# Sums of squares as products with a two-column block of ones, and a new order of the steps, in a fused convolution, attention and expert kernel

## The chip, the cores and the metric

The kernel runs on one core of one Trainium2 chip. The metric is device time in microseconds (us) of one execution. All data are float32.

## What is computed

The reference is a small vision tower on 16 images of 64 channels and 56 x 56 pixels. Cut to what matters:

```python
t = _unfold3x3(x)                                   # [B, HW, 9*C]
h1 = relu(t @ W1 + b1)
s = sigmoid(h1 @ W2 + b2)
h = (t * s) @ W3 + b3
h = concatenate([cls_tok, h], axis=1)
# attention part, on _layernorm(h)
h = x + linear_attention(rmsnorm(x, w_norm1), w_qkv, w_out, b_out)
return h + rmsnorm(h, w_norm2)
# expert part, on _layernorm(h): router, top 2 of 6 experts of three layers, weighted sum
h = h + _L0_ffn_ref(_layernorm(h), ...)
```

Each of the three norms needs, for every pixel, the sum over 64 channels of the squares of something: of the centred input (part a), of the attention's residual (part b, root mean square) and of the centred input of the experts (part b, variance).

## The kernel before

**Tiling.** Two images lie on the 128 partitions, 64 channels each. The work is cut into 56 blocks of 8 rows (448 pixels, four tiles of 112), and a last small block holds the class tokens. Each engine runs its own program, written by hand as a loop over steps, and every line of the loop calls a function for a block of the current step minus an offset. So one step works on several blocks: the convolution part (`w1`, `w2`, `w3`) on one, the first norm and the keys and queries on the one before, attention, experts and output on blocks 8 to 11 steps older. All order across engines is by semaphores; within an engine instructions go in the order of the loop.

**TensorE, the functions of the change.** `to_tokens` (L375 to L380) transposes four tiles of 128 x 112 with the identity as the moving operand, 128 columns each, into a whole PSUM bank. It is called by `var_mean_a` (of sq_a), `mean_sq_b` (of sq_b) and `var_mean_b` (of sq_c). `to_channels` (L386) transposes tiles the other way: `spread_u`, `spread_hn`, `spread_b`, `spread_c` and `att_channels` use it. L324 and L328 are `w1`, L352 and L356 `w2`, L368 and L371 `w3`, L400 `center_a`, L416 `q_prod`, L443 `kv_prod`, L455 `kv_outer`, L482 `attention`, L508 `out_proj`, L523 `center_b`, L545 `router`, L559 `logits`, L570 `gates_channels`, L594 `expert_h1`, L614 `expert_h2`, L622 `expert_bias`, L631 `expert_out`, L647 `out_tokens`. A float32 product is two recorded passes, each with its own weight load; a transpose is one.

**VectorE.** After `to_tokens`, `sum_channels` (L946, TENSOR_REDUCE) sums each group of 64 of the 512 columns, and a TENSOR_SCALAR turns the sums into a variance. GpSimd raises it to the power -1/2 (L877), VectorE spreads the result over 64 columns (`spread_copy`, L951), TensorE transposes it back (`to_channels`), and VectorE multiplies (`normed_u`, `normed_hn`, `rms_normed`, `normed_b`).

**ScalarE.** `gate_tanh` (L701, nine per block) follows `w2`; `w2(s, m)` waits for the tanh of `w2(s, m-1)`, since two PSUM banks are used in turn. `hidden` is L693, `unfold_out` L710 (it empties the bank of `w3`, which `expert_h1(…, 0)` then uses), `square_b` L764, `router_relu` L789, `gates_copy` L811, `relu1` L820, `relu2` L830.

**DMA.** SyncE issues all transfers on one queue: two loads of x per block, one save of the gates, two reads that spread the gates over partitions (`gate_sp`, which `gate_hidden`, L1270, multiplies with), and one store of the output. The lines that wait there hold up all later ones.

Of the kernel before, what the change touches and what calls it, by code (L numbers as in the profile page):

```python
# [27 lines left out]
LAST_STEP = 76  # L28
# [16 lines left out]
def columns():  # L45
# [3 lines left out]
        ("w1", 5 * C), ("ident", P), ("center", C), ("cls", NCLS),  # L49
# [20 lines left out]
def build(nc, x, pack, gates_d, out):  # L70
    ctx = ExitStack()
    with ctx:
# [14 lines left out]
        def cst(name, a=0, b=None):  # L87
# [16 lines left out]
        sums_a = sb("sums_a", [TILE, 2 * NT])  # L104
        sums_b = sb("sums_b", [TILE, 2 * NT])
        sums_c = sb("sums_c", [TILE, 2 * NT])
# [84 lines left out]
        (gated_set, suma_set, varu_set, varh_set, rxu_set, rxh_set, hn_set, u_set, eq1_set, qf_set, ek1_set, kf_set,  # L191
         kvsum_set, kvm_set, kvnew_set, clsden_set, clsatt_set) = (
            sem(n) for n in ("gated_set", "suma_set", "varu_set", "varh_set", "rxu_set", "rxh_set", "hn_set", "u_set",
                             "eq1_set", "qf_set", "ek1_set", "kf_set", "kvsum_set", "kvm_set", "kvnew_set",
                             "clsden_set", "clsatt_set"))
        (den_set, zed_set, att_set, h2_set, sumb_done, msb_set, rxb_set, nrm_set, sumc_done, varb_set, rxc_set, y_set,
         gate_step, gh_set, res_set) = (
            sem(n) for n in ("den_set", "zed_set", "att_set", "h2_set", "sumb_done", "msb_set", "rxb_set", "nrm_set",
                             "sumc_done", "varb_set", "rxc_set", "y_set", "gate_step", "gh_set", "res_set"))
# [38 lines left out]

        STEPS = range(1, LAST_STEP + 1)

# [4 lines left out]
        def _(sp):  # L245
# [63 lines left out]
        def _(pe):  # L309
# [93 lines left out]
            def var_mean_a(r):  # L403
                pe.wait_ge(sqa_set, r + 1)
                to_tokens(L1, sq_a, a_size(r)).then_inc(vara_done, 1)

            def spread_u(r):

                pe.wait_ge(rxu_set, r + 1)
                to_channels(L1, rx_u, a_size(r)).then_inc(rxu_done, 1)  # L410
# [8 lines left out]
            def spread_hn(r):  # L419

                pe.wait_ge(rxh_set, r + 1)
                pe.wait_ge(qf_set, r + 1)
# [88 lines left out]
            def mean_sq_b(t):  # L511
                pe.wait_ge(sqb_set, t)
                to_tokens(F6, sq_b, b_size(t)).then_inc(ms_done, 1)
# [915 lines left out]
```

## Time and profile before

| | us |
|---|---|
| median of 3 runs | 2068.82 |
| the runs | 2064.14, 2068.82, 2079.31 |
| profiled execution | 2064.24 |
| its span, first to last instruction | 2062.5 |

A row of the timeline gives the start of a run of like instructions and how long it lasted; an idle time ahead of it stands in brackets with what ended it. Recorded ends of TensorE's products are modelled, so distances are best read from start to start. In the stretch from 400 to 1600 us the same pattern of instructions repeats every 33.7 us.

### The profile page before, as it was taken

How to read it: one execution, taken by the hardware profiler on the slowest of the kernel's cores; microseconds unless marked ns; L12 is line 12 of the kernel's file. 1: busy time of each engine (PE TensorE's matmuls, PEld its weight loads, DVE VectorE, ACT ScalarE, POOL GpSimd, SP SyncE). 2: the span in 40 equal slices, each digit the busy share in tenths (PEclk: the TensorE clock that was granted, in tenths of full speed). 3: DMA queues.
4: the chain of work that ended last, by engine and by line, in shares of the span. 5: the costliest groups of instructions: out<-in, count | busy, mean ns of one | idle time of the engine just before them, and what ended most of it. 6: DMA issues, size and time to landing. Idle time of an engine off the chain costs nothing.

```text
span 2062.5 us, 38206 instructions
## 1 busy us (share of the span) xinstructions
PE 1929.0 (94%) x13033; PEld 809.1 (39%) x13033; DVE 1295.1 (63%) x3687; ACT 1086.0 (53%) x2213; POOL 499.9 (24%) x346
## 2 busy tenths in 40 slices
PE   7888999999999999999999999999999999977775
PEld 2333344434444443444444444444444434333332
DVE  3455667576767676766667666767576767654553
ACT  3443555555555555555565655555555555543333
POOL 0112222222222222222222222222222222222120
PEclk9999999999999999999999999999999999978887
DMA  3121242424242423333333424242424232223222
GB/s 114 69 77 51 54 110 59 115 58 115 58 115 65 108 84 89 89 85 95 78 101 72 108 65 112 61 115 58 115 60 114 74 99 73 49 64 64 59 50 61
DMA packets 77184, 168.31 MB, mean 82 GB/s; under 512 B 6048, under 2 KB 62272, under 8 KB 76992
## 3 DMA queue, kind: packets, MB, share of 16 engines
q1 hardware_dynamic: 76992, 165.87, 31.0%
q8 instruction: 105, 1.72, 0.4%
q14 instruction: 87, 0.71, 0.1%
HBM read 151.80 MB, written 14.05 MB: 80 GB/s over the span
## 4 chain that ended last, share of the span: by engine, by line
issue 70%; POOL 19%; PE 8%; ACT 1%; DMA 1%; DVE 1%; POOLq 0%; SPq 0%; ACTq 0%; DVEq 0%
POOL rstd_b L877 4%; POOL rms_b L877 4%; POOL rstd_h L877 4%; POOL sum_b L899 3%; POOL h L915 3%; PE ps L352 2%; PE ps L324 2%; PE ps L368 1%; PE ps L386 0%; ACT th L701 0%; DMA gate_sp<-gates_d 0%; PE ps L371 0%; PE ps L400 0%; PE ps L443 0%; PE ps L631 0%
## 5 line engine op out<-in xcount | busy, mean ns | idle before, releaser
L701 ACT ACTIVATE th<-ps,b_half 128x448 f32<-128x448 f32 x504 | 300.5, 635 | 294.8 <-PE ps L352 247.3
L941 DVE SCALAR_TENSOR_TENSOR gated<-th,x_tile 128x448 f32<-128x448 f32 x504 | 307.6, 621 | 63.8 <-ACT th L701 37.7
L352 PE MATMUL ps<-h,packed 64*128 64x448 f32 x896 | 226.9, 582 | 30.9 <-ACT f L830 16.3
L1270 DVE TENSOR_TENSOR gh<-f,gate_sp 128x448 f32<-128x448 f32 (+1 forms) x342 | 190.6, 612 | 101.1 <-DMA gate_sp<-gates_d 88.5
L820 ACT ACTIVATE f<-ps,packed 128x448 f32<-128x448 f32 (+1 forms) x342 | 196.4, 627 | 107.5 <-PE ps L594 107.5
L830 ACT ACTIVATE f<-ps,packed 128x448 f32<-128x448 f32 (+1 forms) x342 | 201.6, 634 | 84.0 <-DVE gh L1270 82.8
L368 PE MATMUL ps<-gated,w_half 128*64 128x448 f32 x896 | 207.0, 562 | 0.0
L877 POOL TENSOR_TENSOR rstd_u<-var_u,exponent 112x8 f32<-112x8 f32 (+1 forms) x57 | 92.3, 1619 | 468.9 <-DVE var_u L967 468.9
L324 PE MATMUL ps<-x_tile,packed 128*64 128x448 f32 x896 | 185.2, 555 | 8.6 <-DMA x_tile<-x_rows 7.0
L594 PE MATMUL ps<-y,packed 64*128 64x448 f32 (+1 forms) x684 | 182.1, 610 | 2.9 <-ACT f L820 2.4
L946 DVE TENSOR_REDUCE sums_c<-ps 112x8 f32<-112x512 f32 (+1 forms) x57 | 39.0, 684 | 225.6 <-PE ps L379 225.6
L614 PE MATMUL ps<-f,packed 64*64 64x448 f32 (+1 forms) x1368 | 164.7, 551 | 9.4 <-ACT f L830 9.3
L631 PE MATMUL ps<-gh,packed 128*64 128x448 f32 (+1 forms) x684 | 163.9, 591 | 6.8 <-DVE gh L1270 6.5
L877 POOL TENSOR_TENSOR rms_b<-ms_b,exponent 112x8 f32<-112x8 f32 (+1 forms) x57 | 92.9, 1630 | 297.2 <-DVE ms_b L1123 297.2
L877 POOL TENSOR_TENSOR rstd_b<-var_b,exponent 112x8 f32<-112x8 f32 (+1 forms) x57 | 92.9, 1630 | 258.8 <-DVE var_b L1150 258.8
L899 POOL TENSOR_TENSOR sum_b<-ring,h 128x448 f32<-128x448 f32 x56 | 67.6, 1208 | 361.3 <-DVE h L1113 361.3
L718 ACT ACTIVATE xc_a<-ps 128x448 f32<-128x448 f32 (+1 forms) x57 | 30.6, 537 | 208.7 <-PE ps L400 208.7
L352 PEld LDWEIGHTS ps<-h,packed 64*128 64x128 f32 x896 | 69.8, 187 | 147.7 <-ACT th L701 58.2
L324 PEld LDWEIGHTS ps<-x_tile,packed 128*64 128x64 f32 x896 | 61.8, 139 | 98.0 <-issue 97.8
L915 POOL TENSOR_TENSOR h<-nrm_b,sum_b 128x448 f32<-128x448 f32 (+1 forms) x57 | 63.5, 1114 | 143.3 <-DVE nrm_b L1140 143.3
L877 POOL TENSOR_TENSOR rstd_h<-var_h,exponent 112x8 f32<-112x8 f32 (+1 forms) x57 | 92.3, 1619 | 0.0
L368 PEld LDWEIGHTS ps<-gated,w_half 128*64 128x64 f32 x896 | 49.5, 136 | 104.5 <-issue 62.4
(140 smaller groups left out, 3036.5 us busy)
## 6 DMA issues: line engine op xcount, KB each, us to landing
gate_sp<-gates_d SPq DMA_DIRECT2D x112, 672.0 KB, 7.6
x_tile<-x_rows SPq DMA_DIRECT2D x56, 696.0 KB, 5.4
x_tile<-x_rows SPq DMA_DIRECT2D x56, 580.0 KB, 3.9
out<-out_t SPq DMA_DIRECT2D x56, 224.0 KB, 5.2
gates_d<-gates_c SPq DMA_DIRECT2D x56, 21.0 KB
packed<-pack SPq DMA_DIRECT2D x1, 682.0 KB, 9.3
packed<-pack SPq DMA_DIRECT2D x1, 448.0 KB, 5.9
packed<-pack SPq DMA_DIRECT2D x1, 366.0 KB, 3.0
```

What stands on the lines that cost most here:

```text
L324: pe.matmul(as_rows(bank(L0, p0=64 * img, p1=64 * img + 64)), cst("w1", m * C, (m + 1) * C), x_view(s, 2 * m + img), start=(m == 0), stop= ...
L352: pe.matmul(bank(S0 + img), cst("w2", m * P, (m + 1) * P)[half(img)], h1[half(img), :], start=True, stop=True).then_inc(s_done, 1)
L368: pe.matmul(bank(L0, p0=64 * img, p1=64 * img + 64), w3_half[:, m * C:(m + 1) * C], gated[u % 4][:, :], start=(m == 0), stop=False).then_i ...
L594: pe.matmul(bank(L0 + img, n), cst("ew1", ep * P, (ep + 1) * P)[half(img)], y[f % 2][half(img), 0:n], start=True, stop=True).then_inc(fh1_ ...
L614: pe.matmul(ps[col, S0 + img, 0:n], cst("ew2", ep * C, (ep + 1) * C)[half(top)], f1[(2 * ep + img) % 4][half(top), 0:n], start=True, stop= ...
L631: pe.matmul(bank(M0, n, 64 * img, 64 * img + 64), cst("ew3", j * C, (j + 1) * C), gh[j % 4][:, 0:n], start=False, stop=(ep == 2)).then_inc ...
L701: act.activation(th[(u + s) % 4][:, :], bank(S0 + u % 2), ACT.Tanh, bias=b2_half[:, m:m + 1], scale=0.5).then_inc(th_set, 1)
L820: act.activation(f1[j % 4][:, 0:n], bank(L0 + j % 2, n), ACT.Relu, bias=cst("eb1")[:, j // 2:j // 2 + 1]).then_inc(f1_set, 1)
L830: act.activation(f2[j % 4][:, 0:n], bank(S0 + j % 2, n), ACT.Relu, bias=cst("eb2")[:, j:j + 1]).then_inc(f2_set, 1)
L877: return pool.tensor_tensor(dst[0:tw, 0:n], src[0:tw, 0:n], exponent[0:tw, 0:n], ALU.pow)
L941: dve.scalar_tensor_tensor(as_rows(gated[u % 4][:, :]), as_rows(th[(u + s) % 4][:, :]), 1.0, x_view(s, u), ALU.add, ALU.mult).then_inc(gat ...
L1270: dve.tensor_tensor(gh[j % 4][:, 0:n], f2[j % 4][:, 0:n], gate_sp[:, j % 2 * (E // 2) + j // 2, 0:n], ALU.mult).then_inc(gh_set, 1)
```

## The change

Three things. First, `to_tokens` becomes `sum_squares`: four products per call with the squares as the stationary operand (128 x 112, as before) and a block of ones of two columns as the moving one (column 0 has ones in the 64 rows of the first image, column 1 in those of the second). The sums come out ready in 2 of a bank's columns per tile. Second, `sum_channels`, its three calls, their buffers and their semaphores go, and the TENSOR_SCALARs read PSUM. Third, all five loops are written in a new order, with new offsets, and some waits follow it.

```diff
-            def to_tokens(b, src, geo):
+            def sum_squares(b, src, geo):
                 nt, tw = geo
                 for k in range(nt):
-                    mm = pe.transpose(ps[0:tw, b, k * P:(k + 1) * P], src[:, k * tw:(k + 1) * tw], ident)
+                    mm = pe.matmul(ps[0:tw, b, 2 * k:2 * k + 2], src[:, k * tw:(k + 1) * tw], cst("ones"), start=True,
+                                   stop=True)
...
-            def sum_channels(dst, b, nt, tw, done):
-                dve.tensor_reduce(dst[0:tw, 0:2 * nt], ps[0:tw, b, 0:nt * P].rearrange("p (g c) -> p g c", c=C),
-                                  AX_X, ALU.add).then_inc(done, 1)
...
-                dve.tensor_scalar(var_b[0:tw, 0:2 * nt], sums_c[0:tw, 0:2 * nt], 1.0 / C, EPS_LN,
+                dve.tensor_scalar(var_b[0:tw, 0:2 * nt], ps[0:tw, F6, 0:2 * nt], 1.0 / C, EPS_LN,
...
+    put("ones", np.repeat(np.eye(2, dtype=f32), C, axis=0))
```

The order of TensorE (the old one is in the kernel above):

```diff
+                if 1 <= step - 9 <= CLS_T: var_mean_b(step - 9)
+                if 1 <= step <= BLOCKS: w1(step, 4)
+                if 0 <= step - 1 <= BLOCKS: center_a(step - 1)
+                if 1 <= step - 10 <= CLS_T: expert_h2(step - 10, 2); expert_out(step - 10, 0); expert_out(step - 10, 1)
+                if 1 <= step <= BLOCKS: w2(step, 0)
+                if 0 <= step - 1 <= BLOCKS: var_mean_a(step - 1)
+                if 1 <= step - 9 <= CLS_T: spread_c(step - 9)
+                if 1 <= step - 10 <= CLS_T: expert_out(step - 10, 2)
+                if 1 <= step <= BLOCKS: w2(step, 1)
+                if 1 <= step - 9 <= CLS_T: router(step - 9)
+                if 1 <= step - 8 <= BLOCKS: att_channels(step - 8)
+                if 1 <= step - 9 <= CLS_T: logits(step - 9)
+                if 1 <= step <= BLOCKS: w2(step, 2); w3(step, 0)
+                if 0 <= step - 1 <= BLOCKS: spread_u(step - 1)
+                if 1 <= step <= BLOCKS: w2(step, 3)
+                if 0 <= step - 1 <= BLOCKS: kv_prod(step - 1)
+                if 1 <= step <= BLOCKS: w3(step, 1); w2(step, 4)
+                if 0 <= step - 1 <= BLOCKS: q_prod(step - 1)
+                if 1 <= step <= BLOCKS: w3(step, 2); w3(step, 3)
+                if 1 <= step - 8 <= CLS_T: out_proj(step - 8)
+                if 1 <= step <= BLOCKS: w3(step, 4)
+                if 1 <= step - 9 <= CLS_T: gates_channels(step - 9); expert_h1(step - 9, 0)
+                if 1 <= step - 8 <= CLS_T: mean_sq_b(step - 8)
+                if 1 <= step - 10 <= CLS_T: out_tokens(step - 10)
+                if 0 <= step - 1 <= BLOCKS: spread_hn(step - 1)
+                if 1 <= step - 9 <= CLS_T: expert_h2(step - 9, 0)
+                if 0 <= step - 1 <= BLOCKS: kv_outer(step - 1)
+                if 1 <= step - 9 <= CLS_T: expert_bias(step - 9); expert_h1(step - 9, 1)
+                if 1 <= step - 8 <= CLS_T: spread_b(step - 8)
+                if 1 <= step - 7 <= BLOCKS: attention(step - 7)
+                if 1 <= step - 9 <= CLS_T: expert_h1(step - 9, 2); expert_h2(step - 9, 1)
+                if 1 <= step - 8 <= CLS_T: center_b(step - 8)
+                if 1 <= step + 1 <= BLOCKS: w1(step + 1, 0); w1(step + 1, 1); w1(step + 1, 2); w1(step + 1, 3)
```

The parts of the new orders of ScalarE and SyncE that the prediction speaks of:

```diff
ScalarE
+                if 0 <= step - 2 <= BLOCKS: exp_q(step - 2)
+                if 1 <= step - 1 <= BLOCKS: unfold_out(step - 1)
+                if 1 <= step - 10 <= CLS_T: gates_copy(step - 10)
+                if 0 <= step - 2 <= BLOCKS: copy_v(step - 2, 1)
+                if 1 <= step - 9 <= CLS_T: square_b(step - 9)
...
+                if 1 <= step <= BLOCKS: gate_tanh(step, 0); gate_tanh(step, 1); gate_tanh(step, 2)
+                if 1 <= step - 9 <= CLS_T: router_relu(step - 9)
+                if 1 <= step <= BLOCKS: gate_tanh(step, 3); gate_tanh(step, 4); gate_tanh(step, 5)
SyncE
-                if 1 <= step - 10 <= CLS_T: save_gates(step - 10)
-                if 1 <= step - 12 <= CLS_T: store_out(step - 12)
-                if 1 <= step - 10 <= CLS_T: spread_gates(step - 10)
                 if 3 <= step + 2 <= BLOCKS: load_x(step + 2)
+                if 1 <= step - 8 <= CLS_T: spread_gates(step - 8)
+                if 1 <= step - 7 <= CLS_T: save_gates(step - 7)
+                if 1 <= step - 10 <= CLS_T: store_out(step - 10)
```

The loops run over steps 0 to 68 in place of 1 to 76. The first and the last instruction of TensorE that belong to a block stand 11 to 12 steps apart in both orders.

## Rows read from the trace of the kernel before

**Rows 1.** Windows: us; busy PE, PEld, DVE, ACT, POOL; TensorE clock, DMA share, GB/s
```profile
400.00:1600.00 1200.00, 1180.90 (x8204) 496.86 (x8204) 803.40 (x2295) 682.59 (x1384) 315.13 (x214) 1.00 0.34 89
...
1800.00:2062.00 262.00, 192.93 (x1127) 84.51 (x1120) 129.12 (x412) 100.12 (x211) 47.45 (x37) 0.80 0.27 59
```
**Rows 2.** Timeline of TensorE, one repeat: start, us, line, operands, count
```profile
1003.40 0.65 PE L379 MATMUL ps<-packed,sq_b 128*112 128x128 f32 x4
1003.89 0.55 PE L386 MATMUL ps<-packed,rx_h 112*128 112x112 f32 x4
...
1014.17 0.65 PE L379 MATMUL ps<-packed,sq_c 128*112 128x128 f32 x4
1014.75 3.23 PE L324 MATMUL ps<-x_tile,packed 128*64 128x448 f32 x16
...
1020.96 0.60 PE L379 MATMUL ps<-packed,sq_a 128*112 128x128 f32 x4
1021.49 0.97 PE L631 MATMUL ps<-gh,packed 128*64 128x448 f32 x4
1022.85 1.02 PE L352 MATMUL ps<-h,packed 64*128 64x448 f32 x4 [0.39 <-ACT f L830]
...
1037.11 0.65 PE L379 MATMUL ps<-packed,sq_b 128*112 128x128 f32 x4
```
**Rows 3.** The same timeline, logits and the groups around it
```profile
1025.46 1.02 PE L352 MATMUL ps<-h,packed 64*128 64x448 f32 x4
1026.41 0.58 PE L545 MATMUL ps<-y,packed 64*32 64x224 f32 x8
...
1027.84 0.56 PE L559 MATMUL ps<-packed,rh 64*112 64x12 f32 x8
1028.33 0.97 PE L368 MATMUL ps<-gated,w_half 128*64 128x448 f32 x4
...
1030.19 0.97 PE L508 MATMUL ps<-att_c,packed 64*64 64x448 f32 x4
1030.99 0.92 PE L416 MATMUL ps<-u_a,wq_n 64*64 64x448 f32 x4
1031.84 1.13 PE L443 MATMUL ps<-wkv_n,u_a 64*112 64x128 f32 x16
```
**Rows 4.** Timeline of the weight loads of L379, in a window of 0.02 us
```profile
1014.22 0.14 PEld L379 LDWEIGHTS ps<-packed,sq_c 128*112 128x112 f32 x1
```
**Rows 5.** Lines of VectorE: the sums that go; busy us, mean ns | idle before
```profile
L946 DVE TENSOR_REDUCE sums_c<-ps 112x8 f32<-112x512 f32 (+1 forms) x57 | 39.0, 684 | 225.6 <-PE ps L379 225.6
```
**Rows 6.** Timeline of TensorE before the experts have begun: two products w2 in a row
```profile
116.65 1.02 PE L352 MATMUL ps<-h,packed 64*128 64x448 f32 x4
118.91 1.02 PE L352 MATMUL ps<-h,packed 64*128 64x448 f32 x4 [1.24 <-ACT th L701]
...
136.66 1.02 PE L352 MATMUL ps<-h,packed 64*128 64x448 f32 x4
```
**Rows 7.** Timeline of ScalarE in the same repeat as rows 2
```profile
1005.79 0.64 ACT L710 ACTIVATE ring<-ps,packed 128x448 f32<-128x448 f32 x1 [0.40 <-PE ps L371]
...
1027.08 0.45 ACT L789 ACTIVATE rh<-ps,packed 128x224 f32<-128x224 f32 x1
1027.43 0.62 ACT L701 ACTIVATE th<-ps,b_half 128x448 f32<-128x448 f32 x1
```
**Rows 8.** Timeline of TensorE: last group of w3 ahead of unfold_out
```profile
1004.75 0.97 PE L371 MATMUL ps<-gated,w_half 64*64 64x448 f32 x4
```
**Rows 9.** Timelines of ScalarE, of SyncE's queue and of VectorE: one block's gates
```profile
1004.86 0.53 ACT L811 ACTIVATE gates_c<-ps 12x448 f32<-12x448 f32 x1 [1.30 <-PE ps L570]
...
1004.57 0.83 SPq L255 DMA_DIRECT2D x_tile<-x_rows  x2
...
1010.46 1.25 SPq L274 DMA_DIRECT2D gate_sp<-gates_d  x2
...
1019.76 0.62 DVE L1270 TENSOR_TENSOR gh<-f,gate_sp 128x448 f32<-128x448 f32 x1 [1.82 <-DMA gate_sp<-gates_d]
```

More of the change, by code:

```diff
@@ L27 @@
 CLS_T = BLOCKS + 1
-LAST_STEP = 76
+LAST_STEP = 68
 SLOTS = 10
@@ L512, in mean_sq_b @@
                 pe.wait_ge(sqb_set, t)
-                to_tokens(F6, sq_b, b_size(t)).then_inc(ms_done, 1)
+                sum_squares(F6, sq_b, b_size(t)).then_inc(ms_done, 1)
             def spread_b(t):
@@ L527, in var_mean_b @@
                 pe.wait_ge(sqc_set, t)
-                to_tokens(F6, sq_c, b_size(t)).then_inc(varb_done, 1)
+                sum_squares(F6, sq_c, b_size(t)).then_inc(varb_done, 1)
             def spread_c(t):
@@ L652, in _ @@
             for step in STEPS:
-                if 1 <= step - 9 <= CLS_T: out_proj(step - 9)
-                if 0 <= step - 2 <= BLOCKS: q_prod(step - 2); kv_prod(step - 2)
-                if 1 <= step - 1 <= BLOCKS: w2(step - 1, 3); w3(step - 1, 1); w3(step - 1, 2); w2(step - 1, 4)
-                if 1 <= step - 1 <= BLOCKS: w3(step - 1, 3)
-                if 1 <= step - 9 <= CLS_T: mean_sq_b(step - 9)
-                if 0 <= step - 2 <= BLOCKS: spread_hn(step - 2)
-                if 1 <= step - 10 <= CLS_T: gates_channels(step - 10)
@@ L660, in _ @@
-                if 1 <= step - 1 <= BLOCKS: w3(step - 1, 4)
-                if 0 <= step - 2 <= BLOCKS: kv_outer(step - 2)
-                if 1 <= step - 11 <= CLS_T: out_tokens(step - 11)
-                if 1 <= step - 10 <= CLS_T: expert_h1(step - 10, 0)
-                if 1 <= step - 8 <= BLOCKS: attention(step - 8)
-                if 1 <= step - 9 <= CLS_T: spread_b(step - 9)
-                if 1 <= step - 10 <= CLS_T: expert_h1(step - 10, 1); expert_h2(step - 10, 0)
-                if 1 <= step - 9 <= CLS_T: center_b(step - 9)
@@ L858, in _ @@
-                if 0 <= step - 1 <= BLOCKS: exp_q(step - 1)
-                if 1 <= step - 9 <= CLS_T: gate_exp(step - 9)
-                if 0 <= step - 1 <= BLOCKS: copy_v(step - 1, 0); exp_k(step - 1, 0); exp_k(step - 1, 1)
-                if 1 <= step <= BLOCKS: gate_tanh(step, 6); gate_tanh(step, 7)
-                if 1 <= step - 8 <= CLS_T: square_b(step - 8)
-                if 1 <= step - 9 <= CLS_T: gate_top(step - 9)
-                if 1 <= step <= BLOCKS: gate_tanh(step, 8)
-                if 0 <= step - 1 <= BLOCKS: copy_v(step - 1, 1)
@@ L866, in _ @@
-                if 1 <= step - 9 <= CLS_T: gates_copy(step - 9)
-                if 1 <= step <= BLOCKS: unfold_out(step)
-                if 1 <= step - 10 <= CLS_T: out_copy(step - 10)
-                if 1 <= step - 9 <= CLS_T: relu1(step - 9, 0); relu1(step - 9, 1); relu1(step - 9, 2)
-                if 1 <= step - 9 <= CLS_T: relu1(step - 9, 3); relu2(step - 9, 0); relu2(step - 9, 1)
-                if 1 <= step - 8 <= CLS_T: center_b(step - 8); square_c(step - 8)
+                if 1 <= step - 9 <= CLS_T: gate_top(step - 9)
@@ L1330, in _ @@
-                if 1 <= step - 8 <= CLS_T: mean_sq_b(step - 8)
 def kernel(**inputs):
```

156 lines of the change are left out of this document (74 added, 82 removed).

## The prediction

> **What bounds the kernel now.** I read the windows first. In the stretch from 400 to 1600 us TensorE is busy for 1180.90 of 1200 us at a granted clock of 1.00, VectorE for 803 and ScalarE for 683 [rows 1]. So TensorE sets the pace there. Next comes the timeline of one repeat: the group of sq_b starts at 1003.40 and again at 1037.11, a period of 33.71 us [rows 2]. TensorE's idle time is 19.1 us of 1200, or 0.54 us a period, and the one place of the repeat where it stands in brackets is ahead of `w2(…, 0)`, which waits for `relu2` [rows 2]. 47 periods run at this pace: the convolution has 56 steps, and from its tenth on the experts run beside it. Ahead of them are nine shorter steps, and behind them (1800 us to the end) a stretch where TensorE is busy for 193 of 262 us at a mean clock of 0.80 and chains across engines set the time [rows 1]. What a change does to TensorE's list, and where it makes TensorE wait, counts 47 times. What it takes from VectorE counts only where TensorE waits for VectorE.
>
> **The products in place of the transposes.** From start to next start the three groups of transposes cost 0.49, 0.58 and 0.53 us, 1.60 together [rows 2]. The new group has the same four stationary tiles of 128 x 112, but each float32 product is two passes with a weight load each, so eight loads where there were four. The trace has no full-height product with so few columns. The nearest row is `logits` (L559): 12 moving columns, 112 stationary ones, eight passes in four pairs, a pair being the two halves of the rows side by side. It takes 0.49 us from start to next start [rows 3]. With 12 columns the streaming is next to nothing, so the loads set it: about 0.10 us a pair and 0.10 at the end. Are the two loads of a pair simultaneous (0.10 each) or one behind the other (0.05 each)? A full-height product has no partner, so this decides. With simultaneous loads the new group costs 8 x 0.10 + 0.10 = 0.88 us, otherwise 0.49.
>
> For 0.05 speaks the load inside the old group: the second load of sq_c starts at 1014.22, 0.05 us behind the first [rows 2, 4]. But that is a transpose, one pass. For 0.10 speaks that pairs of equal kind elsewhere gain from being side by side: 16 passes of L324 with 448 columns take 3.16 us, 0.395 a pair [rows 2]. I take 0.88, as the nearest two-pass row reads most simply so, and keep 0.49 as the lower end. Three groups: 2.64 - 1.60 = +1.04 us a period (lower end -0.13).
>
> **The sums that go.** Three TENSOR_REDUCEs of 0.68 us leave VectorE [rows 5]. VectorE has a third of its time free [rows 1], and in the repeat TensorE doesn't wait for it where these sums stand. I cost this at nothing in the 47 periods. It shortens two chains of the last stretch by 0.4 us each (0.68 less the longer group).
>
> **The new order, first what it saves.** A group that has the same shape on the array as the one before it is cheaper: `out_proj` and `q_prod`, both 64 x 64, take 0.80 and 0.85, while two groups of changing shape take 1.86 from 1028.33 to 1030.19 [rows 3]. The pair thus saves 0.21 us for one change of shape. I count the changes in both orders, with four shapes (full; column halves for `w1`, `w3`, `kv_outer`, `expert_out`; row halves for `w2`, `kv_prod`, `attention`, `expert_h1`, `logits`; quarters for the rest) and `router` and `expert_bias` by themselves. Before, 39 groups with 8 equal neighbours, 31 changes; after, 39 groups with 11 equal neighbours (among them `logits` and `w2(2)`, `w2(4)` and `q_prod`, `attention` and `expert_h1(2)`, `mean_sq_b`, `out_tokens` and `spread_hn`), 28 changes. Three fewer at 0.2: -0.60 us. Bounds: 0 to -0.9.
>
> **Then what it makes TensorE wait for.** The waits before, 0.54 us a period, go as a term and are counted anew.
>
> - `w2(1)` to `w2(2)`. In between stand `router`, `att_channels` and `logits`: 0.95 + 0.51 + 0.53 + 0.40 = 2.39 us of work. On ScalarE `router_relu` now stands between tanh 2 and tanh 3, as it did before: `w2(1)` started at 1025.46 and tanh 3 ended at 1028.05, 2.59 later [rows 3, 7]. With 0.13 for the signal `w2(2)` can't start before 2.72. Before, it started 3.8 us after; now it waits 0.33 us.
> - The other `w2` are 2.3 us or more apart, and two tanh need 2.26 [rows 6]. No wait, but no slack either between `w2(2)` and `w2(3)`.
> - `w3(4)` to `expert_h1(0)`: only `gates_channels` (0.55) is between them. `unfold_out` started 1.04 us behind the start of `w3(4)` and took 0.64 [rows 7, 8], and with the signal that is 1.8; the work between is 1.4. Wait 0.37 us.
> - `expert_h1(0)` to `mean_sq_b`: ScalarE has `unfold_out`, `gates_copy`, `copy_v` and `square_b` to do in this order behind `w3(4)`, some 2.9 us to the end of the last, and TensorE arrives at 2.7. Wait 0.23 us.
>
> Together 0.93 us, -0.54 for those that go: +0.39. Bounds: -0.54 (none) to +1.5 (each late by 0.3 more, and `w2(3)`, `w2(4)` too, since VectorE's gate chain and `gate_exp` stand ahead of tanh 6).
>
> **The gates' way through DRAM.** SyncE's order changes: the gates of a block are saved, then comes the output's store, then the load of x, and only then the two reads that spread the gates. Before, x went out first (1004.57), the save stood behind it on the queue, the spread went out at 1010.46, and VectorE could use it at 1019.76: 14.4 us from the end of `gates_copy` at 1005.39 [rows 9]. The same bytes are in the way now, only in another order, so I keep 14.4. In my layout of the new period `gates_copy` ends at 21.3, the gates are there at 35.7, which is 1.1 into the next period of 34.5, and `expert_out(0)` wants two products of VectorE at about 2.5. It fits by 0.3 us. x lands some 8 us after its issue at 22, and `w1` wants it at 31. Cost nothing, with little slack.
>
> **Start and end.** The steps without experts are chains of `w2` and tanh in both orders, 20.0 us each now, from 116.65 to 136.66 [rows 6]. In the end stretch two shorter sums stand against `gates_channels` now ahead of `mean_sq_b`, which puts the whole gate chain of VectorE into the way of the norm. I take 0, bounds -15 to +15.
>
> **Sum.** 1.04 - 0.60 + 0.39 = +0.83 us a period, x 47 = +39 us on the profiled execution's 2064.2: 2103. The median of the runs shown is 4.6 above that execution; I go half way and predict 2106. A difference of about 1% (20 us) is what a measurement of this kernel tells from no change.
>
> [...]
>
> **The rivals.**
>
> - A, the forecast: the groups cost 0.88 and the waits come. 2106, likely 2080 to 2140. Chance 0.48.
> - B, the other side: loads cost 0.05 even without a partner, so the group costs 0.49 or less. -0.13 - 0.60 + 0.39 = -0.34 x 47 = -16: 2050, and 2030 if in addition the waits are half as long. It decides at once: below 0.55 us a group the change gains. For it: the load at 1014.22. Chance 0.15.
> - C: the groups cost 0.88 but the new waits don't come, since the layout is off by a few tenths and other work stands between. 1.04 - 0.60 - 0.54 = -0.10 x 47: 2062, no difference. Chance 0.22.
> - D: the gates come late, since 1.3 MB of x now stand directly ahead of the spread. Each us late costs a us in each period; 2 us late is 34.5 + 2, so 2.8 x 47: 2200. For it: the wait of 1.82 us on VectorE before [rows 9]. Against it: the sum of bytes is the same. Chance 0.08.
> - E: the end stretch alone, 25 us to either side. Chance 0.07.
>
> **Range and chances.** 2048 to 2160: it takes in A and C, leaves out most of B and D. Faster by over 1% is B's better half and a part of E: 0.13. Within 1% is C, the rest of B and the low part of A: 0.29. Slower by over 1%: 0.58.
>
> **What would show it.** In the profile of the changed kernel: the new line of `sum_squares` with eight passes and 0.85 to 0.9 us from its start to the next group's (A, C) or about 0.5 (B). TensorE's idle time in the middle stretch: 0.9 us a period with L352, L594 and the sums' line as the waiters (A), 0.3 or less (C). The period: 34.5 (A), 33.6 (C), 33.4 (B), over 36 (D) with VectorE's L1270 waiting for gate_sp. The prediction is wrong in its main step if the group is cheap, and in its second if the period is 34 or less while the group costs 0.88.

## The result, and the profile after

| | before | after |
|---|---|---|
| median, us | 2068.82 | 2123.4 |
| range of five runs of each, us | 2063.36 to 2079.6 | 2107.43 to 2126.32 |
| profiled execution, us | 2064.24 | 2114.62 |
| its span, us | 2062.5 | 2112.7 |

The ratio is 1.024, 95% interval 1.0185 to 1.0288: slower, though it stays open whether by more or less than 2%. The forecast was 2106. Every kernel below was run beside the kernel before, and its ratio goes by that; the medians of the kernel before were between 2065 and 2076 us in these sets.

To see where the 50 us of the profiled executions are, I cut each trace at two points: the first product of `w1` of the tenth block (the experts begin to run beside the convolution) and of the 56th (the last block of the convolution). The middle has 46 periods. Each length comes from one profiled execution, and the five of the changed kernel spread over 19 us, so a difference of under 10 us between two kernels' stretches says little by itself.

| us | start, w1(1) to w1(10) | middle, w1(10) to w1(56) | end, w1(56) to the last instruction | a period |
|---|---|---|---|---|
| before | 198.0 | 1552.6 | 304.9 | 33.75 |
| after | 211.9 | 1562.9 | 330.6 | 33.98 |
| difference | +13.9 | +10.3 | +25.7 | +0.23 |

The prediction had +0.83 a period and nothing at the ends. Four fifths of the loss stand at the ends, so it is the total that came out nearly right, and not the place.

The windows of the changed kernel come first: the start, the middle, and the stretch of [rows 1] (columns as there).

```profile
7.00:219.00 212.00, 172.38 (x1072) 70.19 (x1072) 88.86 (x210) 79.60 (x164) 36.16 (x21) 0.91 0.17 61
400.00:1600.00 1200.00, 1163.42 (x8584) 514.23 (x8582) 746.10 (x2197) 680.23 (x1380) 391.05 (x212) 1.00 0.34 87
1800.00:2062.00 262.00, 217.31 (x1182) 96.45 (x1186) 122.73 (x371) 98.35 (x197) 54.78 (x37) 0.75 0.27 57
```

Against [rows 1]: in the middle TensorE is busy for 17 us less of 1200, though the products take longer than the transposes did; VectorE has 57 us less; GpSimd, which the change doesn't touch, has 391 in place of 315. In the last window TensorE is busier (217 against 193) at a lower clock (0.75 against 0.80). The changed kernel reaches its end stretch 25 us later; from 1810 us in the kernel before and 1835 in the changed one to the last instruction it is 186 of 252 us at 0.79 against 217 of 277 at 0.73. The start ran at 0.91. The kernel before has there:

```profile
7.00:205.00 198.00, 169.18 (x1040) 65.33 (x1041) 95.33 (x218) 80.65 (x166) 31.24 (x21) 0.96 0.20 71
```

The timeline of TensorE, one repeat, answers to [rows 2 and 3]:

```profile
1005.18 0.95 PE L376 MATMUL ps<-packed,sq_c 128*112 128x2 f32 x8
1006.05 0.59 PE L325 MATMUL ps<-x_tile,packed 64*64 64x448 f32 x2
...
1010.35 0.95 PE L376 MATMUL ps<-packed,sq_a 128*112 128x2 f32 x8
1011.16 0.58 PE L384 MATMUL ps<-packed,rx_c 112*128 112x112 f32 x4
...
1018.93 1.13 PE L445 MATMUL ps<-wkv_n,u_a 64*112 64x128 f32 x16 [0.28 <-DVE u_a L992]
...
1020.90 0.59 PE L353 MATMUL ps<-h,packed 64*64 64x448 f32 x2
1020.91 0.59 PE L415 MATMUL ps<-u_a,wq_n 64*64 64x448 f32 x2
1021.32 0.54 PE L353 MATMUL ps<-h,packed 64*64 64x448 f32 x2
1021.34 0.54 PE L415 MATMUL ps<-u_a,wq_n 64*64 64x448 f32 x2
1021.81 1.80 PE L365 MATMUL ps<-gated,w_half 128*64 128x448 f32 x8
1023.54 0.59 PE L510 MATMUL ps<-att_c,packed 64*64 64x448 f32 x2
1023.56 0.59 PE L368 MATMUL ps<-gated,w_half 64*64 64x448 f32 x2
...
1025.40 1.02 PE L600 MATMUL ps<-y,packed 64*128 64x448 f32 x4 [0.39 <-ACT ring L717]
1026.50 0.95 PE L376 MATMUL ps<-packed,sq_b 128*112 128x2 f32 x8
1027.31 0.66 PE L653 MATMUL ps<-packed,res 128*112 128x128 f32 x4
```

A group of four float32 products leaves eight passes here (x8) and eight weight loads, where the four transposes of a group left four of each in the kernel before. It takes 0.87, 0.81 and 0.81 us from start to next start. `expert_h1(0)` (L600) waits 0.39 us for `unfold_out`. Two things the prediction had not: `kv_prod` (L445) waits for `u_a`, and the last `w2` (L353) and `q_prod` (L415) run side by side, four passes each in 0.91 us for both. So do `out_proj` (L510) and `w3(4)` (L368), in 0.92 us. The kernel before has such a pair too, which the prediction didn't see, `center_a` (L400) with `w1(4)` (L328):

```profile
1017.91 0.59 PE L400 MATMUL ps<-ring,packed 64*64 64x448 f32 x2
1017.92 0.59 PE L328 MATMUL ps<-x_tile,packed 64*64 64x448 f32 x2
```

Inside a group of the new products the trace has the passes 0.098 us apart, and the weight loads too. The two loads of the old group that the prediction read as 0.05 us apart are the first two only; the third and the fourth come 0.11 us apart, as the transposes do. So a pass costs about 0.10 us in both, and the new group is dearer because it has eight passes in place of four. For the load and not the streaming speaks `kv_outer` (L457), whose stationary operand has 64 columns in place of 112 and the moving one 65: its pairs start every 0.059 us.

The list of TensorE's waits over the whole span (us in total, times, longest) gives these their sums:

```profile
PE ps L510 <- ACT att_c L763: 20.4, 7, 2.9
PE ps L600 <- ACT ring L717: 18.2, 47, 0.4
PE ps L445 <- DVE u_a L992: 14.7, 48, 0.8
PE ps L349 <- ACT th L708: 14.6, 18, 1.2
PE ps L637 <- DVE gh L1260: 10.8, 37, 0.8
```

Waits that come 37 to 48 times stand mostly in the middle; the one that comes 7 times stands in the end stretch. `gh` is waited for in 20 of the 46 periods, `unfold_out` and `u_a` in all of them.

### The profile page after: what moved, and what is told of

It is laid out like the page before. It is cut to its first block and busy times, and to the rows that moved or that the text cites. A ratio compares the mean times of both kernels' runs of the same rounds, so it can differ in the third digit from the quotient of the medians.

```text
span 2112.7 us, 39499 instructions
## 1 busy us (share of the span) xinstructions
PE 1951.1 (92%) x13708; PEld 856.4 (41%) x13708; DVE 1204.6 (57%) x3516; ACT 1088.5 (52%) x2213; POOL 610.5 (29%) x346
## 5 line engine op out<-in xcount | busy, mean ns | idle before, releaser
L1260 DVE TENSOR_TENSOR gh<-f,gate_sp 128x448 f32<-128x448 f32 (+1 forms) x342 | 200.6, 615 | 267.9 <-issue 226.2
L948 DVE SCALAR_TENSOR_TENSOR gated<-th,x_tile 128x448 f32<-128x448 f32 x504 | 300.5, 616 | 39.6 <-PE ps L365 31.0
L883 POOL TENSOR_TENSOR rstd_u<-var_u,exponent 112x8 f32<-112x8 f32 (+1 forms) x57 | 163.8, 2873 | 340.0 <-DVE var_u L962 340.0
L349 PE MATMUL ps<-h,packed 64*128 64x448 f32 x896 | 234.8, 601 | 22.3 <-ACT th L708 14.6
L883 POOL TENSOR_TENSOR rstd_b<-var_b,exponent 112x8 f32<-112x8 f32 (+1 forms) x57 | 136.4, 2393 | 391.2 <-DVE var_b L1141 391.2
L600 PE MATMUL ps<-y,packed 64*128 64x448 f32 (+1 forms) x684 | 189.1, 630 | 20.8 <-ACT ring L717 18.2
L620 PE MATMUL ps<-f,packed 64*64 64x448 f32 (+1 forms) x1368 | 173.6, 577 | 3.2 <-ACT f L837 3.2
L637 PE MATMUL ps<-gh,packed 128*64 128x448 f32 (+1 forms) x684 | 161.6, 566 | 11.2 <-DVE gh L1260 10.8
L700 ACT ACTIVATE h<-ps,packed 128x448 f32<-128x448 f32 x56 | 35.5, 635 | 200.5 <-PE ps L325 200.5
L1133 DVE SCALAR_TENSOR_TENSOR nrm_b<-h,packed,ps 128x448 f32<-128x448 f32 (+1 forms) x57 | 38.3, 672 | 105.1 <-PE ps L384 105.1
L600 PEld LDWEIGHTS ps<-y,packed 64*128 64x128 f32 x684 | 58.5, 204 | 76.6 <-issue 73.4
```

Of the source, the lines that this page charges most:

```text
L349: pe.matmul(bank(S0 + img), cst("w2", m * P, (m + 1) * P)[half(img)], h1[half(img), :], start=True, stop=True).then_inc(s_done, 1)
L600: pe.matmul(bank(L0 + img, n), cst("ew1", ep * P, (ep + 1) * P)[half(img)], y[f % 2][half(img), 0:n], start=True, stop=True).then_inc(fh1_ ...
L620: pe.matmul(ps[col, S0 + img, 0:n], cst("ew2", ep * C, (ep + 1) * C)[half(top)], f1[(2 * ep + img) % 4][half(top), 0:n], start=True, stop= ...
L637: pe.matmul(bank(M0, n, 64 * img, 64 * img + 64), cst("ew3", j * C, (j + 1) * C), gh[j % 4][:, 0:n], start=False, stop=(ep == 2)).then_inc ...
L883: return pool.tensor_tensor(dst[0:tw, 0:n], src[0:tw, 0:n], exponent[0:tw, 0:n], ALU.pow)
L948: dve.scalar_tensor_tensor(as_rows(gated[u % 4][:, :]), as_rows(th[(u + s) % 4][:, :]), 1.0, x_view(s, u), ALU.add, ALU.mult).then_inc(gat ...
```

## The experiments

Busy and idle in the tables below are TensorE's in a period: its busy share of the window from 400 to 1600 us times the period.

### Products and order, each alone

The first two kernels make a square of four with before and after. The first is the kernel before with the new products and without the VectorE sums (and with one more wait ahead of `spread_u`, since the bank is now read by the TENSOR_SCALARs):

```diff
-                    mm = pe.transpose(ps[0:tw, b, k * P:(k + 1) * P], src[:, k * tw:(k + 1) * tw], ident)
+                    mm = pe.matmul(ps[0:tw, b, 2 * k:2 * k + 2], src[:, k * tw:(k + 1) * tw], cst("ones"), start=True,
+                                   stop=True)
...
-                sum_channels(sums_b, F6, nt, tw, sumb_done)
-                dve.wait_ge(sumb_done, t)
```

> The products and the sums read from PSUM, in the old order. Theory P (a product group costs 0.3 us more than a transpose group, since each of its eight weight loads takes about 0.1 us): the period in the middle grows from 33.75 us by 3 x 0.3 = 0.9 to about 34.6, that is 47 x 0.9 = +42 us, less some 8 us that shorter chains give back in the end stretch: about 2098 us in the profiled execution. Rival Q (the group is no dearer in its place, since waits close by absorb it; the loss is the new order's): within 10 us of before.

Measured: 2102.43 us, ratio 1.019 (1.0162 to 1.0223), 2101.97 in the profiled execution. The total is near the expected 2098, the parts aren't: the middle grew by 20 us and not 42, the start by 15, and the end gave nothing back. The second is the changed kernel with the transposes and the VectorE sums back:

```diff
-                    mm = pe.matmul(ps[0:tw, b, 2 * k:2 * k + 2], src[:, k * tw:(k + 1) * tw], cst("ones"), start=True,
-                                   stop=True)
+                    mm = pe.transpose(ps[0:tw, b, k * P:(k + 1) * P], src[:, k * tw:(k + 1) * tw], ident)
...
+                sum_channels(1, F6, nt, tw)
+                dve.wait_ge(summed[1], t)
```

> The new order with the old transposes and VectorE sums. Theory P: TensorE's list gets 0.9 us a period shorter than in the changed kernel, so the middle's period falls from 34.0 to about 33.2, 47 x 0.8 = -38 us; the longer chains take some 10 us back at both ends: about 2087 us. Rival Q: as the changed kernel or slower, 2115 or more, since VectorE's sums now stand in its densest stretch.

Measured: 2071.61 us, ratio 1.004 (1.0021 to 1.005). Theory P had this the wrong way round: the middle is as long as in the changed kernel, and the ends, where it expected a loss of 10 us, are 41 shorter.

| profiled, us | start | middle | end | period | busy | idle |
|---|---|---|---|---|---|---|
| before | 198.0 | 1552.6 | 304.9 | 33.75 | 33.21 | 0.54 |
| products, old order | 213.2 | 1572.4 | 307.2 | 34.18 | 34.05 | 0.13 |
| transposes, new order | 207.2 | 1562.0 | 293.8 | 33.96 | 32.13 | 1.83 |
| after | 211.9 | 1562.9 | 330.6 | 33.98 | 32.94 | 1.04 |

The windows from 400 to 1600 us that the last two columns come from, in the order of the table's second and third rows:

```profile
400.00:1600.00 1200.00, 1195.57 (x8536) 533.16 (x8535) 728.22 (x2174) 673.64 (x1369) 314.01 (x212) 1.00 0.32 87
```
```profile
400.00:1600.00 1200.00, 1135.37 (x8142) 471.50 (x8142) 827.47 (x2290) 678.32 (x1378) 331.29 (x211) 1.00 0.34 87
```

The busy column adds up almost exactly: the products cost TensorE 0.84 us in the old order and 0.81 in the new one, and the new order saves 1.08 with transposes and 1.11 with products. The idle column doesn't. The products fill idle time: in the old order 0.41 of their 0.84, in the new one 0.79 of 0.81. And the new order pays for its 1.1 us with idle time of its own. What that is, the waits of the kernel with transposes say:

```profile
PE ps L638 <- DVE gh L1271: 46.4, 66, 1.2
```

TensorE waits for `gh`, the hidden layer times its gates, in all but three of the 46 periods. At the ends the two edits don't add up either. The order alone makes the end 11 us shorter, the products alone 2 us longer, both together 26 us longer. No run takes the VectorE sums out without putting the products in, so what their going gave is not shown by itself.

### The end stretch: an order, or the clock?

The longest wait there is that of `out_proj` for the copy of the attention (20.4 us, 2.9 each). On ScalarE the exp of the gates stands ahead of that copy. The first theory was that this chain sets the end:

```diff
+                if step >= 58 and step - 8 <= BLOCKS: att_copy(step - 8)
                 if 1 <= step - 9 <= CLS_T: gate_exp(step - 9)
...
-                if 1 <= step - 8 <= BLOCKS: att_copy(step - 8)
+                if 1 <= step - 8 <= BLOCKS and step < 58: att_copy(step - 8)
```

> The changed kernel, with att_copy ahead of gate_exp on ScalarE in the steps from 58 on alone. Theory E (the end stretch is longer since out_proj waits there for att_copy, which stands behind gate_exp, 2.9 us in each of seven steps): the distance of out_proj from step to step falls from 30.7 to about 28, -20 us in all, middle and start unchanged. Rival F (gates_channels and expert_h1 ahead of mean_sq_b hold the norm up just as long, so the wait only moves): less than 6 us gained, with the idle time now ahead of L572 or L376.

Measured: 2123.11 us, ratio 1.029 (1.026 to 1.032), end 337.9. It failed, and rival F holds. The wait left L510 and came back, longer, at the next group:

```profile
PE ps L572 <- DVE g_all L1251: 35.2, 9, 4.6
```

The second theory was the clock. Nothing of the computation changes if the block of ones is repeated to 48 or 128 columns: the surplus columns are overwritten by the next tile's or not read.

```diff
-        ("w1", 5 * C), ("ident", P), ("center", C), ("ones", 2), ("cls", NCLS),
+        ("w1", 5 * C), ("ident", P), ("center", C), ("ones", 128), ("cls", NCLS),
...
-                    mm = pe.matmul(ps[0:tw, b, 2 * k:2 * k + 2], src[:, k * tw:(k + 1) * tw], cst("ones"), start=True,
+                    mm = pe.matmul(ps[0:tw, b, 2 * k:2 * k + 128], src[:, k * tw:(k + 1) * tw], cst("ones"), start=True,
```

> The changed kernel, with the block of ones 48 columns wide in place of 2 (its two columns repeated; each tile's surplus columns are written over by the next tile or not read). Streaming 48 columns hides behind the weight loads, so the group should still cost 0.81 to 0.87 us. Theory K (the granted clock at both ends fell since the array streams almost nothing during the three groups, where the transposes streamed 128 columns each): mean granted clock of the end stretch back from 0.73 to 0.79 or more, the end from 330.6 to some 305 us, the start from 212 to 207 us, the middle unchanged: 2080 to 2090 us. Rival R (the clock is low there because the new order leaves TensorE idle in longer pieces, and the products' width has no part in it): clock and time as in the changed kernel, 2115.

> The same with 128 columns of ones, as many as a transpose moves, and in two passes. The group is now bound by streaming: eight passes of 0.107 us and the end, 1.0 us, 0.12 more than in the changed kernel, three times, 47 times: middle +15 us if TensorE's list sets the period. Theory K: end and start at least as short as with 48 columns. Rival R: both as in the changed kernel or longer.

Measured: 2100.49 us with 48 columns, ratio 1.013 (1.0092 to 1.0174), end 315.5; 2075.96 us with 128, ratio 1.001 (0.9994 to 1.0032), start 200.8, middle 1566.9, end 292.7. With 48 columns theory K came out in part: the passes still stand 0.098 us apart, a group costs 0.82 to 0.92 us and the end is 15 us shorter (some 25 expected), but the start is 211.0 and the total is above the range of 2080 to 2090. With 128 columns it holds in full, and the middle grew by 4 us in place of 15. The groups of 128 columns cost more, with their passes 0.109 us apart: 1.06 us in place of 0.87 in this one and 0.96 in place of 0.81 in the other two:

```profile
1027.90 1.13 PE L376 MATMUL ps<-packed,sq_c 128*112 128x128 f32 x8
1028.96 0.59 PE L325 MATMUL ps<-x_tile,packed 64*64 64x448 f32 x2
```

and still the kernel is 47 us faster than with two columns. In the profiled executions it is 45: 49 less at the ends, 4 more in the middle. How it happens is seen in one step of the end stretch, in windows of 5 us (the clock is the third number from the right). First the changed kernel, then the one with 128 columns:

```profile
1950.00:1955.00 5.00, 2.04 (x16) 1.02 (x16) 3.13 (x17) 1.34 (x4) 0.00 (x0) 0.88 0.00 0
1955.00:1960.00 5.00, 4.86 (x20) 2.35 (x17) 1.41 (x6) 2.16 (x4) 0.00 (x0) 0.50 0.18 50
1960.00:1965.00 5.00, 5.00 (x18) 1.97 (x19) 1.51 (x2) 1.23 (x2) 2.73 (x2) 0.50 0.93 204
1965.00:1970.00 5.00, 5.00 (x28) 2.71 (x26) 1.52 (x4) 1.69 (x3) 1.13 (x1) 0.50 0.40 74
```
```profile
1950.00:1955.00 5.00, 2.05 (x22) 1.15 (x16) 2.75 (x15) 1.34 (x4) 0.00 (x0) 0.75 0.00 0
1955.00:1960.00 5.00, 4.86 (x17) 1.89 (x14) 1.79 (x7) 1.92 (x4) 0.00 (x0) 0.50 0.17 49
1960.00:1965.00 5.00, 5.00 (x23) 2.36 (x22) 1.51 (x2) 1.47 (x3) 2.73 (x2) 0.73 0.77 192
1965.00:1970.00 5.00, 4.03 (x38) 1.97 (x36) 3.43 (x8) 3.74 (x8) 1.13 (x1) 1.00 0.46 88
```

Both fall from the full clock to half of it (from 1.00 to 0.50) while TensorE stands in the wait of 2.9 us ahead of `out_proj`, at 1953.8 and 1952.5, and TensorE is busy with hardly a break behind it in both. The one with 128 columns is back at 1.00 at 1962.7, within the window from 1960 to 1965 (0.73), behind the group of sq_b; with two columns the clock is at half until 1970.9. In the timelines the passes that stand behind that group show it:

```profile
1958.54 1.65 PE L376 MATMUL ps<-packed,sq_b 128*112 128x2 f32 x8
...
1964.55 1.86 PE L600 MATMUL ps<-y,packed 64*128 64x448 f32 x4
```
```profile
1958.98 2.05 PE L376 MATMUL ps<-packed,sq_b 128*112 128x128 f32 x8
...
1964.09 1.02 PE L600 MATMUL ps<-y,packed 64*128 64x448 f32 x4
```

From `out_proj` to `center_b` it is 17.5 us with two columns and 13.7 with 128. In the sum over the end stretch TensorE runs at half the clock for 155 us with two columns, 128 with 48, 68 with 128, and 77 with the transposes in the same order; over the start for 40, 37, 14 and 24 us. In the old order it is 110 us of the end and 50 of the start with two columns, 105 and 16 with the transposes.

The time lost at the ends follows these numbers, and in size too. The group L600 above takes 1.80 us from start to next start at half the clock and 0.95 at the full one, so by an estimate from these rows 1 us less at the low clock can give back at most some 0.5 us. From two columns to 128 the end has 88 us less at the low clock and is 38 shorter, the start 26 and 11. From before to the products in the old order the start has 34 us more at the low clock and is 15 longer, the end 5 and 2. So against the transposes the end suffers from two columns only in the new order; why the old order's end is spared wasn't tried. What it is in a wider product that the clock goes by was not tried by itself.

Is it so in the old order too? There the start had grown by 15 us with the products, and that could have been the chain through the sums. The same widening on the kernel with the products in the old order:

> The old order with the products, ones repeated to 128 columns. Clock theory: the start falls from 213 to about 200 us, the end from 307 to about 295, the middle rises by at most 18 us over 1572: total about 2090 against 2102 with two columns. Rival (in the old order the start is long because the chain through the sums is longer with products, whatever the clock): start stays at 213, total 2115.

Measured: 2091.27 us, ratio 1.009 (1.006 to 1.0117); start 196.6, middle 1594.7, end 288.8, period 34.67. The start is back, and its time at half the clock fell from 50 to 6 us, so it was the clock there as well. The middle rose by 22 us, more than the 18 allowed: with TensorE idle for 0.13 us a period there is nothing left to hide the wider products.

### GpSimd's power, held up

Why does `u_a` come late? It needs `rstd_u` from GpSimd, and the timelines of GpSimd and VectorE of the changed kernel show this:

```profile
1013.50 3.09 POOL L883 TENSOR_TENSOR rstd_u<-var_u,exponent 112x8 f32<-112x8 f32 x1 [3.55 <-DVE var_u L962]
```
```profile
1013.40 1.68 DVE L948 SCALAR_TENSOR_TENSOR gated<-th,x_tile 128x448 f32<-128x448 f32 x3
```

The power takes 3.09 us in place of 1.64. It starts 0.1 us behind a row of three `gated`, each of which reads two tiles from SBUF. It ends 1.5 us after that row ends at 1015.08, as if it had begun there. Over the whole run its mean rises from 1619 to 2873 ns. The same is seen on `rstd_b`: it starts at 1007.46 inside a row of `gh` (two inputs in SBUF), takes 2.50 us and ends 1.5 us behind that row's end at 1008.44; its mean rose from 1630 to 2393 ns. In the kernel before, `rstd_b` starts inside `att` 53 times, which reads one input from SBUF and one from PSUM, and takes 1.65 us. My reading is that a power that starts inside a row with both inputs in SBUF is held until the row ends; by what, no run shows. If that is the cause, putting `scales_a` (which sends var_u off) ahead of the experts' norm on VectorE must help:

```diff
+                if 0 <= step - 1 <= BLOCKS: scales_a(step - 1)
                 if 1 <= step - 9 <= CLS_T: normed_b(step - 9)
                 if 1 <= step - 10 <= CLS_T: result(step - 10)
-                if 0 <= step - 1 <= BLOCKS: scales_a(step - 1)
```

> The changed kernel, with scales_a ahead of normed_b and result on VectorE. Theory L (GpSimd's power of var_u takes 2.87 us in place of 1.62 because it starts beside a row of VectorE instructions that read two operands from SBUF and is held until the row ends): rstd_u falls to about 1.65 us, TensorE's wait for u_a (14.7 us in all) goes, the middle's period falls by 0.2 to 0.3, -10 to -14 us. Rival M (the long GpSimd times have no effect on TensorE, u_a waits for something else): rstd_u shorter or not, the total within 4 us.

Measured: 2095.84 us, ratio 1.015 (1.0115 to 1.0188). The power now starts ahead of the row:

```profile
1035.36 1.64 POOL L883 TENSOR_TENSOR rstd_u<-var_u,exponent 112x8 f32<-112x8 f32 x1 [1.64 <-DVE var_u L962]
1036.96 1.64 POOL L883 TENSOR_TENSOR rstd_h<-var_h,exponent 112x8 f32<-112x8 f32 x1
```
```profile
1037.04 1.69 DVE L948 SCALAR_TENSOR_TENSOR gated<-th,x_tile 128x448 f32<-128x448 f32 x3
```

`rstd_u` now ends just ahead of the row. `rstd_h` starts 0.08 us ahead of it and runs beside it, and neither is slower (1.64 us, and 1.69 for the row): so what costs is a start inside the row. The wait of `kv_prod` is gone from the list, and the middle is 20 us shorter (1542.8), more than its 14.7 and than the 10 to 14 expected. The edit also sends `var_u` off earlier, and no run parts that from the shorter power; the stretch of the power by 1.45 us is longer than the longest wait of `kv_prod` (0.8), so it alone can account for the wait. The start is as it was (212.3), the end 6 us longer (336.7) with 20 us more at half the clock.

### Two groups side by side

The new order puts the last `w2` next to `q_prod`, each 64 rows by 64 columns. One line moves `q_prod` two groups down:

```diff
-                if 0 <= step - 1 <= BLOCKS: q_prod(step - 1)
-                if 1 <= step <= BLOCKS: w3(step, 2); w3(step, 3)
+                if 1 <= step <= BLOCKS: w3(step, 2)
+                if 0 <= step - 1 <= BLOCKS: q_prod(step - 1)
+                if 1 <= step <= BLOCKS: w3(step, 3)
```

> The changed kernel, with q_prod moved from its place behind w2(4) to behind w3(2). Theory S (w2(4) and q_prod use the two opposite pairs of quarters of the array and run side by side, 0.91 us for both, so one of them is free, and the new order wins this back twice a period): the two now cost 0.9 us more and two more changes of shape 0.1 to 0.2 each: period from 34.0 to about 35.0, +45 us. Rival N (other engines set the period by now, TensorE has 1.0 us of idle time in it): less than +15 us.

Measured: 2177.41 us, ratio 1.05 (1.0457 to 1.0542); middle 1610.7, +48 us, 1.04 a period, as theory S had it; the start is 12 us longer too. The two groups now take 0.90 us each (the next one behind `q_prod` starts at 1026.43):

```profile
1023.73 0.97 PE L353 MATMUL ps<-h,packed 64*64 64x448 f32 x4
1024.63 0.97 PE L365 MATMUL ps<-gated,w_half 128*64 128x448 f32 x4
1025.53 0.97 PE L415 MATMUL ps<-u_a,wq_n 64*64 64x448 f32 x4
```

### The gates' way, and a faster version

The kernel with transposes in the new order has 1.83 us of idle time a period. Of the spread of the gates and the loads of x, the profile's list of DMA issues gives the median time from issue to landing (the last column; before it the KB of each). Changed kernel:

```profile
gate_sp<-gates_d SPq DMA_DIRECT2D x112, 672.0 KB, 10.1
```

In the kernel before it was 7.6. The way as a whole didn't get longer, though. Over the repeats from 400 to 1600 us the traces have a median of 14.4 us from the end of `gates_copy` to the first `gh` before and 14.3 after: the spread is issued 1.9 us behind the copy in place of 5.1, and both of its reads have landed 12.2 us behind the issue in place of 9.2. There the loads of x stood on the queue before the gates were saved; now they stand between the save and the spread. This edit issues them behind the spread and, so that they aren't late, one step earlier (`load_x(step + 3)`). Together with the transposes and `scales_a` first:

```diff
-                if 3 <= step + 2 <= BLOCKS: load_x(step + 2)
                 if 1 <= step - 8 <= CLS_T: spread_gates(step - 8)
+                if 3 <= step + 3 <= BLOCKS: load_x(step + 3)
```

> The new order with the old transposes and VectorE sums, scales_a first, and the load of x issued one step earlier, behind the spread of the gates and ahead of the save. Theory G (in the new order with transposes the period of 33.96 us is set by the gates' way through DRAM: 1.3 MB of x stand ahead of the spread): the gates arrive some 10.5 us after gates_copy in place of 14, TensorE's wait for gh (46 us in all) goes, the period falls to 33.0 or below, and the total to about 2025 us. Rival H (VectorE's list or the tanh chain sets the period): 33.5 or more, 2050 us and above.

Measured: 1998.51 us, ratio 0.963 (0.9602 to 0.9659), faster than both kernels. The spread of the gates lands in 7.7 us, the loads of x in 10.9 and 9.1, for which TensorE doesn't wait once the first block is in. The way from `gates_copy` to the first `gh` is 10.6 us, the 10.5 of theory G, and the period 32.46; the total is 26 us better than expected.

```profile
gate_sp<-gates_d SPq DMA_DIRECT2D x112, 672.0 KB, 7.7
```

The last three runs divide that gain and put the change's products into it:

> The new order with transposes and VectorE sums, scales_a first, loads of x where the change has them. It divides the 69 us that the middle gained between the two edits. Theory (the gates' way through DRAM is what TensorE waited for, 46 us in all): scales_a alone gives about 20 us, middle 1540, median 2050; the rest, 45 us, is the loads. Rival (an earlier scales_a lets everything slide and the loads do little): middle below 1510, median below 2020.

> The best order found (scales_a ahead of the experts' norm on VectorE, the loads of x one step earlier and behind the spread of the gates) with the change's own two-column products. Theory (a group of products costs 0.35 us more than one of transposes wherever TensorE is full, and keeps the clock low at the ends): the middle is that of the transposes' version plus 43 us at most, 1493 + 43 = 1536, start 212, end 330: profiled about 2083, median about 2080, that is 0.5 to 1% slower than before. Rival (the loads of x gain nothing once the products are in, since TensorE waited only 11 us for gh there): middle 1543 as with scales_a alone, median 2096. Second rival (the products' cost is hidden in waits here as it partly was in the changed kernel): middle below 1515, median 2060.

> The same order, with the block of ones repeated to 128 columns (only the first two of each tile's sums are read, the others are overwritten or left). Clock theory: start 200 and end 290 as with the transposes, middle 0.13 x 3 x 46 = 18 us above that of the two-column version at most: total 2040 to 2050, faster than before by 1 to 1.5%, and faster than the two-column version though each of its groups is slower. Rival (the ends depend on something else than the clock): start 212 and end 330, total 2095.

| | median, us | ratio to before | start | middle | end | busy | idle |
|---|---|---|---|---|---|---|---|
| transposes, scales first | 2057.63 | 0.992 (0.9885 to 0.995) | 204.8 | 1548.6 | 294.7 | 31.96 | 1.70 |
| the same, x loads behind the spread | 1998.51 | 0.963 (0.9602 to 0.9659) | 201.5 | 1493.2 | 288.8 | 31.79 | 0.67 |
| products, x loads behind the spread | 2074.22 | 1.000 (0.9976 to 1.0022) | 214.5 | 1522.5 | 335.8 | 32.58 | 0.52 |
| the same, 128 columns | 2046.53 | 0.985 (0.9819 to 0.9889) | 200.9 | 1540.1 | 297.2 | 32.97 | 0.51 |

Of the 69 us that the middle gained with transposes, `scales_a` gives 13 (some 20 expected) and the loads 55 (45 expected). With `scales_a` alone TensorE still waits 43.1 us for `gh`. In the best order the two-column products cost 29 us in the middle and 60 at the ends of the profiled executions. These lie 89 us apart, the medians 76, or 3.8% (2074.22 against 1998.51), so 60 is on the high side. The clock theory held for 128 columns, start 200.9 and end 297.2; TensorE runs at half the clock for 90 us of that end, against 180 with two columns and 73 with the transposes. The first theory for the two-column version was 14 us too high in the middle (1536 expected), and its second rival (below 1515) didn't hold either. So the products' price is mostly paid once the waits that hid it are gone: 0.79 us of TensorE a period, 0.64 of it in the time.

## Why the prediction was right, and where it was not

It was right in the side and near in the size (2106 forecast, 2123.4 measured). The parts:

- **The group's price** (0.88 us, +1.04 a period): 0.87, 0.81 and 0.81 measured; 0.81 to 0.84 more busy time a period. The rival of cheap loads (B) falls. What spoke for it, a load 0.05 us behind the first, was a misreading: the next two come 0.11 apart. The passes of the new groups stand 0.098 us apart, near the forecast's 0.10, and with 48 columns too: up to there the columns add nothing, as it took the 12 of `logits` to do.
- **The sums that go, at nothing**: not shown by themselves, since they went together with the products. The two together cost 0.84 us of TensorE and 0.43 of the period in the old order; the rest was idle time before.
- **The handovers** (31 to 28, -0.60 a period, at most -0.90): -1.1 measured, beyond the bound. Equal neighbours were priced as a change of shape saved, 0.2 us. But two neighbours on different quarters of the array run side by side and cost 0.91 us together, so such a pair saves some 0.9. The new order has `w2(4)` with `q_prod` and `out_proj` with `w3(4)`; moving `q_prod` away cost 1.04 a period. The four groups take 3.45 us before and 1.83 after, and some 0.5 of that is lost in other places of the order. The prediction counted the first pair, gave it 0.2, and did not name the second. This is the term of the middle that was mis-sized. The trace of the kernel before holds a case of it, `center_a` beside `w1(4)`.
- **The new waits** (+0.39 net, three named): idle time rose from 0.54 to 1.04, +0.50. `expert_h1(0)` for `unfold_out` was exact (0.39 against 0.37). `expert_h1(0)` to `mean_sq_b` is 1.10 us, of which some 0.15 is waiting (0.23 predicted). `w2(2)` doesn't wait in the repeat. (The 0.13 us that the forecast gave the signal to `w2` is 0.05 behind a tanh and 0.15 behind `relu2` in the trace of the kernel before.) Missed were `kv_prod` for `u_a`, 14.7 us, which comes with the power that now starts inside a row of `gated`, and `gh`, 10.8 us.
- **The gates, "it fits by 0.3"**: the way was priced rightly, a median of 14.3 us against 14.4 (13.9 in the repeat shown), and "the same bytes are in the way" held for it. Both loads of x, given 8 us to land, had landed in a median of 7.2, and in 5.8 before. What was wrong is the layout that left 0.3 us of slack (by its own figures the gates are there 1.2 us into the next period, not 1.1): TensorE waits for `gh` 37 times, for 10.8 us. With transposes this wait (46.4 us) ate much of the new order's gain, and shortening the way to 10.6 us took it away.
- **The sum of the middle**: 0.81 - 1.08 + 0.50 = +0.23 a period in place of +0.83, some 10 us in place of 39. The prediction's own sign that its second step is wrong, a period of 34 or less while the group costs 0.88, came true (33.98). The waits came about as large as forecast; it was the saving that was larger.
- **Start and end at 0, within 15**: this is the step that failed. They cost 40 us. The prediction looked at chains of waits there and held the clock as given, though its own row showed 0.80. The clock answered to what TensorE ran: the changed kernel has it at half for 50 us longer in the end stretch and 24 in the start than the kernel before (155 and 40 against 105 and 16), with the transposes in the new order it is 77 and 24, and with the products 128 columns wide, nothing else altered, 68 and 14.

So two errors of opposite sign, -29 in the middle and +40 at the ends, gave a total near the forecast: that the size came out nearly right is luck. Rival C, no new waits, falls by the idle time, though its period (33.6) is nearer to the measured 33.98 than the forecast's 34.5. Rival E named the place of most of the loss and its size, but neither its cause nor the start.

## What to carry to other kernels

A product with few columns isn't cheap by its columns: here a pass cost 0.10 us with 2 and with 48 moving columns and 0.11 with 128, and in the end stretch of this kernel, where TensorE's clock fell to half in a wait of 2.9 us, the narrow products also kept it down (155 us at half with 2 columns, 68 with 128). Price an edit of the tensor engine's list twice, once where the engine is full and once where the clock moves. When an order gains less than its busy time says, look at what waits now, and on a shared queue at what stands between a save and the read that somebody waits for: here, with transposes, the way of the gates was 14.0 us with the loads of x there and 10.6 with them behind the spread.

## What the runs showed that was not expected

- Wider products made the kernel faster: 2123.4 us with 2 columns, 2100.49 with 48, 2075.96 with 128, at the same order and result.
- A GpSimd power of 112 x 8 elements took 3.09 us in place of 1.64 when it started 0.1 us into a row of VectorE instructions with two inputs in SBUF. Another took 1.64 when it started 0.08 us ahead of such a row and ran beside it.
- Two groups of products on different quarters of the array, of different functions and with different operands, ran side by side: 0.91 us for both, 0.90 for each alone. The kernel before had such a pair already.
